# Cross-attention keys and values of five batches made ahead and reloaded from HBM images

### What does this kernel compute?

```python
o      = batch_norm(eight variants)                 # stored by the first part
tokens = sum_k softmax_k(q . o_k) * o_k             # per channel
x      = film(rmsnorm(tokens), q)
q,k,v  = rope(split(x @ qkv_w.T + qkv_b))           # 16 heads of 16
tokens = tokens + masked_attn(q, k, v) @ out_w.T + out_b          # self attention
src    = rmsnorm(fside)                             # depends on an input alone
cq     = rmsnorm(tokens) @ wq.T + bq
ck, cv = src @ wk.T + bk, src @ wv.T + bv
att    = masked_attn(cq, ck, cv) @ mha_out_w.T + mha_out_b        # cross attention
update = att * valid_rows
tokens = tokens + sigmoid([tokens, update] @ gate_w.T + gate_b) * update
g, val = split(rmsnorm(tokens) @ gu_w.T + gu_b)
out    = tokens + (silu(g) * val) @ down_w.T + down_b
```

### Which lines change?

The keys and values of batches 1 to 5 are made while batch 0 is worked on. Their five `fside` inputs are loaded at the start of the second part into tiles that are not yet in use, squared and summed by ScalarE, turned by TensorE and copied back by ScalarE, all before the first square of batch 0's tokens on ScalarE's list. Their 40 projections (ten units of four) take the places of `keep_clock` products in the self and the cross attention of batch 0 and the stretch between them; VectorE scales each unit (`ahead_out`) into a staging image in `hid`, which a transfer stores to HBM. In batches 1 to 5 two transfers load the image into `KX` and `VP[1]`, and `keys_and_values` and `kv_out` are left out of the self attention; nothing takes their places. The loop over batches 2 to 15 becomes two loops, of 4 and 10 rounds, and in the first of them the store of the output is issued behind the loads. Some semaphores are merged.

```diff
+AHEAD = 5
+IMAGE = NT * H * HP + NT * (H * VW + HP - VW)
+images = nc.dram_tensor("images", (AHEAD, P, IMAGE), F32).ap()
+src_ahead = (X3, tok2, tok2b, z, upd)
+srcT_ahead = (X3T, updT, res, th, val)
+staged = hid[:].rearrange("p m c -> p (m c)")
+KX_staged = staged[:, 0:NT * H * HP].rearrange("p (t h e) -> p t h e", t=NT, h=H)
+VP_staged = staged[:, NT * H * HP:IMAGE].rearrange("p (t w) -> p t w", t=NT)
+ms_ahead = sb2("ms_ahead", [P, AHEAD, NT])
+mse_ahead = sb2("mse_ahead", [P, AHEAD, NT])
...
         sp.wait_ge(res_ok, m + 2)
         sp.dma_start(tiles(out[m]), res[:]).then_inc(out_done, 16)
+    def store_image(m):
+        sp.wait_ge(ka_ok, 2 * m)
+        sp.wait_ge(kb_ok, m + 1 if m < AHEAD else m + 2)
+        sp.dma_start(images[m - 1], staged[:, 0:IMAGE]).then_inc(image_out, 16)
+    def load_keys(m):
+        sp.wait_ge(QKT_ps, at(m - 1, 8, 8))
+        sp.dma_start(KX[:].rearrange("p t h e -> p (t h e)"),
+                     images[m - 1][:, 0:NT * H * HP]).then_inc(images_in, 16)
+    def load_values(m):
+        sp.wait_ge(O_ps, at(m - 1, NG, 8))
+        sp.dma_start(VP[1][:].rearrange("p t w -> p (t w)"),
+                     images[m - 1][:, NT * H * HP:IMAGE]).then_inc(images_in, 16)
     sp.dma_start(src[:], tiles(d["fside"][0])).then_inc(src_in, 16)
+    for m in range(1, AHEAD + 1):
+        sp.dma_start(src_ahead[m - 1][:], tiles(d["fside"][m])).then_inc(rope_in, 16)
     sp.dma_start(rope_cos[:], tiles(d["t_cos"])).then_inc(rope_in, 16)
     sp.dma_start(rope_sin[:], tiles(d["t_sin"])).then_inc(rope_in, 16)
     load_q(1)
     load_o(1)
     load_src(1)
+    store_image(1)
     load_q(2)
+    store_image(2)
     load_o(2)
+    store_image(3)
+    sp.wait_ge(image_out, 16 * 3)
+    load_keys(1)
     load_src(2)
+    store_image(4)
+    store_image(5)
+    load_values(1)
     load_q(3)
     load_o(3)
-    with sp.Fori(0, B - 2) as r:
+    sp.wait_ge(image_out, 16 * AHEAD)
+    with sp.Fori(0, AHEAD - 1) as r:
+        load_keys(r + 2)
+        load_src(r + 3)
+        load_values(r + 2)
+        load_q(r + 4)
+        load_o(r + 4)
+        store(r)
+    with sp.Fori(AHEAD - 1, B - 2) as r:
         load_src(r + 3)
         store(r)
         load_q(r + 4)
...
     softmax_kernels(0)
     source_T(0)
     source_squares(0)
+    act.wait_ge(rope_in, 16 * (AHEAD + 2))
+    for m in range(AHEAD):
+        for tt in range(NT):
+            nc.scalar.activation((QK, QKr, QKc)[m // 2][:, m % 2, tt * L:(tt + 1) * L], src_ahead[m][:, tt, :], ACT.Square, scale=L ** -0.5,
+                                 accum_out=ms_ahead[:, m, tt:tt + 1]).then_inc(rstdA_ok, 1)
+    for m in range(AHEAD):
+        act.wait_ge(srcTA_ps, m + 1)
+        nc.scalar.activation(srcT_ahead[m][:].rearrange("p t c -> p (t c)"), ps[AHEAD_BANKS[m]],
+                             ACT.Copy).then_inc(srcTA_ok, 1)
     first_squares(0)
     first_norm_T(0)
     self_attention(0, tail=False)
...
             m = project(KV_BANKS[tt], part * L, tt, srcT, w_min, (1 + part) * L, L, (kt,))
         return m
-    def self_attention(n, tail=True, rest=True):
+    def project_ahead(u, steps):
+        m, tt = u // 2, u % 2
+        if 0 in steps and u:
+            pe.wait_ge(ka_ok, u)
+        for step in steps:
+            part, kt = divmod(step, NT)
+            k_ = project(FILL, part * L, tt, srcT_ahead[m], w_min, (1 + part) * L, L, (kt,))
+        if 3 in steps:
+            k_.then_inc(ka_ps, 1)
+    def self_attention(n, tail=True, rest=True, loaded=False):
         b, f = n - 1, n - 2
         pe.wait_ge(qp_ok, at(n, 2, 2))
-        pe.wait_ge(kb_ok, n + 1)
+        pe.wait_ge(kb_ok, 1 if isinstance(n, int) and n == 0 else n + AHEAD  if isinstance(n, int) else n + AHEAD + 1)
         if tail:
             pe.wait_ge(v_ok, n + 1)
         turn_heads(n, 0)
...
             pe.wait_ge(O_ok, at(b, NG, 8))
             if rest:
                 pe.wait_ge(hid_ok, at(f, MT, MT))
+            else:
+                pe.wait_ge(ka_ok, 2 * AHEAD)
             turn(FILL, O, OT_ps)
         if rest:
             down(f, range(7, 2 * MT), DOWN_BANK).then_inc(down_ps, 1)
         def fill(where, g=None):
             if not tail:
-                keep_clock(FILL, {"first banks": 0, "maxima": 4, "turned": 1, "first values": 0,
-                                  "first pair": 0 if g else 1, "second pair": 2, "last values": 1}[where])
+                if where == "maxima":
+                    project_ahead(0, range(4))
+                if (where, g) in (("turned", 0), ("first pair", 0)):
+                    keep_clock(6, 1)
+                if where == "second pair":
+                    project_ahead(1 + g, (0, 1, 2))
+                if where == "turned" and g >= 1:
+                    project_ahead(g, (3,))
+                if where == "last values":
+                    project_ahead(4, (3,))
             if where == "first banks":
                 pe.wait_ge(QKT_ok, at(n, NG, 2))
                 if rest:
...
                         m = project(FILL, tt * L, tt, OT, w_mout, 0, L)
                     m.then_inc(upd_ps, 1)
                     pe.wait_ge(srcT_ok, n + 1)
-                    keys_and_values(n, 0, (0, 1))
-            if (where, g) == ("turned", 0) and tail:
+                    if not loaded:
+                        keys_and_values(n, 0, (0, 1))
+            if (where, g) == ("turned", 0) and tail and not loaded:
                 keys_and_values(n, 0, (2,))
-            if where == "first values":
-                pe.wait_ge(kv_ok, at(n, 2, 1))
+            if where == "first values" and not loaded:
+                pe.wait_ge(kv_ok, at(product_of(n), 2, 1))
             if (where, g) == ("first pair", 0) and tail:
                 pe.wait_ge(upd_ok, at(b, 2, 2))
                 turn(FILL, upd, updT_ps)
-                keys_and_values(n, 0, (3,)).then_inc(kv_ps, 1)
+                if not loaded:
+                    keys_and_values(n, 0, (3,)).then_inc(kv_ps, 1)
             if (where, g) == ("second pair", 0) and tail:
                 pe.wait_ge(updT_ok, b + 1)
                 gate(b, 0, (0, 1, 2))
...
                 gate(b, 1, (3,)).then_inc(gate_ps, 1)
             if (where, g) == ("second pair", 2) and tail:
                 pe.wait_ge(z_ok, at(b, 2, 2))
-                keys_and_values(n, 1, (0, 1, 2))
-            if (where, g) == ("turned", 3) and tail:
+                if not loaded:
+                    keys_and_values(n, 1, (0, 1, 2))
+            if (where, g) == ("turned", 3) and tail and not loaded:
                 keys_and_values(n, 1, (3,)).then_inc(kv_ps, 1)
             if (where, g) == ("second pair", 3):
                 pe.wait_ge(src_in, at(n, 16, 32))
                 turn(SRC_BANK, src, srcT_ps)
         attention(n, 0, fill)
-    def between_attentions(n, tail=True):
+    def between_attentions(n, tail=True, loaded=False, rest=True):
         b = n - 1
         if tail:
...
         turn(4, O, OT_ps)
         if not tail:
             keep_clock(0, 1)
-        pe.wait_ge(kv_ok, at(n, 2, 2))
+        if loaded:
+            pe.wait_ge(images_in, at(n, 32, 0))
+            if rest:
+                pe.wait_ge(z_ok, at(n - 1, 2, 2))
+        else:
+            pe.wait_ge(kv_ok, at(product_of(n), 2, 2))
         if tail:
             pe.wait_ge(fold_ok, 2)
             gate_up(b, 0, GU_BANKS[0])
...
                 down(f, range(5, 7), DOWN_BANK)
         def fill(where, g=None):
-            if not rest and where in ("turned", "second pair", "last values") and (where, g) != ("turned", 0):
-                if (where, g) == ("second pair", 0):
-                    pe.wait_ge(v_ok, n + 1)
-                keep_clock(FILL, 2 if where == "second pair" else 1)
+            if not rest:
+                if where == "second pair":
+                    if g == 0:
+                        pe.wait_ge(v_ok, n + 1)
+                    project_ahead(6 + g, (0, 1, 2))
+                if where == "turned" and g >= 1:
+                    project_ahead(5 + g, (3,))
+                if where == "last values":
+                    project_ahead(9, (3,))
             if where == "maxima":
                 if rest:
                     pe.wait_ge(hid_ok, at(f, MT, 5))
+                else:
...
     pe.wait_ge(fold_ok, 1)
     for tt in range(NT):
         keys_and_values(0, tt, range(4)).then_inc(kv_ps, 1)
-    keep_clock(0, 12)
+    pe.wait_ge(rope_in, 16 * (AHEAD + 2))
+    for m in range(AHEAD):
+        turn(AHEAD_BANKS[m], src_ahead[m], srcTA_ps)
+    keep_clock(X_BANK, 7)
     pe.wait_ge(X1_ok, 1)
     turn(X_BANK, X, X1T_ps)
+    pe.wait_ge(srcTA_ok, AHEAD)
     keep_clock(0, 2)
     pe.wait_ge(X1T_ok, 1)
     pe.wait_ge(kv_ok, 2)
...
     self_attention(0, tail=False, rest=False)
     between_attentions(0, tail=False)
     cross_attention(0, rest=False)
-    self_attention(1, rest=False)
-    between_attentions(1)
-    with pe.Fori(0, B - 2) as r:
+    self_attention(1, rest=False, loaded=True)
```

(138 more changed lines are left out.)

12 lines of the change are left out of this document (5 added, 7 removed).

### What does the profiler show before the change?

How to read it: one execution, slowest core, us unless ns; L and a number is a source line. 1 busy time by engine, 2 the same in 40 slices (tenths; PEclk the granted TensorE clock), 3 DMA queues, 4 the chain that set the end, 5 groups by cost and what they waited for, 6 DMA issues and landing times.

```text
span 1630.6 us, 34224 instructions
## 1 busy us (share of the span) xinstructions
PE 1556.0 (95%) x12266; PEld 1103.6 (68%) x12266; DVE 1192.0 (73%) x2881; ACT 849.9 (52%) x1597; POOL 285.7 (18%) x463
## 2 busy tenths in 40 slices
PE   7999998999999999999999999999999999999988
PEld 6677766566666666666666666666666666666666
DVE  6799977777676767676767677767676777767653
ACT  5788863445454545454545454545445454545452
POOL 4677842101010101010101010101010000001010
PEclk9999999999999999999999999999999999999999
DMA  8344432201010101010101010101010101010100
GB/s 274 144 191 182 191 157 97 63 16 45 24 46 23 45 13 54 10 58 10 58 10 51 16 51 16 51 14 54 6 61 6 61 6 61 6 61 6 61 1 13
DMA packets 39714, 94.35 MB, mean 58 GB/s; under 512 B 4928, under 2 KB 20704, under 8 KB 39424
## 3 DMA queue, kind: packets, MB, share of 16 engines
q1 hardware_dynamic: 37152, 86.59, 15.4%
q0 software_dynamic: 2176, 7.22, 1.2%
q10 hardware_dynamic: 352, 0.09, 0.0%
HBM read 56.14 MB, written 37.75 MB: 58 GB/s over the span
## 4 chain that ended last, share of the span: by engine, by line
PE 69%; ACT 10%; DVE 4%; issue 2%; ACTq 0%; POOL 0%; DVEq 0%; POOLq 0%
PE bank L1299 17%; PE bank L1374 14%; PE bank L1279 13%; ACT Pt L1097 8%; PE bank L1385 6%; PE bank L1294 4%; PE bank L1393 4%; PE bank L1363 2%; PE bank L1322 2%; PE bank L1354 2%; PE bank L1288 2%; PE bank L1272 2%; ACT QKT L1085 1%; DVE dead L1677 1%; ACT th L1157 0%
## 5 line engine op out<-in xcount | busy, mean ns | idle before, releaser
L1097 ACT ACTIVATE Pt<-bank 128x1024 f32<-128x1024 f32 x256 | 262.0, 1024 | 229.4 <-PE bank L1299 229.4
L1299 PE MATMUL bank<-QKT 32*128 32x256 f32 x2048 | 289.9, 400 | 20.8 <-ACT Pt L1097 1.6
L1294 PE MATMUL bank<-QKT 32*128 32x256 f32 x2048 | 269.8, 400 | 2.5 <-ACT QKT L1085 2.5
L1299 PEld LDWEIGHTS bank<-QKT 32*128 32x128 f32 x2048 | 175.3, 184 | 141.9 <-ACT Pt L1097 66.8
L1374 PE MATMUL bank<-X3T,w_gu 128*128 128x256 f32 x1024 | 251.2, 384 | 0.7 <-ACT X3T L1150 0.7
L1374 PEld LDWEIGHTS bank<-X3T,w_gu 128*128 128x128 f32 x1024 | 186.4, 191 | 28.1 <-DVE VP L1743 4.6
L1767 DVE TENSOR_REDUCE QS<-bank 128x4 f32<-128x1024 f32 x128 | 155.2, 1223 | 52.5 <-PE bank L1294 50.9
L1767 DVE TENSOR_REDUCE QX<-bank 128x4 f32<-128x1024 f32 x128 | 153.8, 1221 | 47.6 <-PE bank L1294 46.8
L1011 POOL TENSOR_TENSOR rstd<-mse,mhalf 128x1 f32<-128x1 f32 x32 | 18.9, 606 | 906.9 <-DVE mse L1830 906.9
L1294 PEld LDWEIGHTS bank<-QKT 32*128 32x128 f32 x2048 | 165.1, 184 | 16.8 <-issue 10.4
L1090 ACT ACTIVATE QKT<-bank 128x256 f32<-128x256 f32 x128 | 49.1, 384 | 238.6 <-PE bank L1322 238.6
(11 more groups left out here) (272 smaller groups left out, 2750.1 us busy)
## 6 DMA issues: line engine op xcount, KB each, us to landing
o<-stored SPq DMA_DIRECT2D x68, 512.0 KB, 3.3
stored<-o SPq DMA_DIRECT2D x64, 512.0 KB, 2.6
src<-in_fside SPq DMA_DIRECT2D x17, 256.0 KB, 2.7
X<-in_x SPq DMA_DIRECT2D x16, 256.0 KB, 6.3
out_dram<-res SPq DMA_DIRECT2D x15, 256.0 KB, 2.2
qrow<-in_cond SPq DMA_DIRECT2D x17, 128.0 KB, 3.4
w_gu<-in_gu_wT POOLq DMA_DIRECT2D x1, 2048.0 KB, 12.9
w_down<-in_down_wT POOLq DMA_DIRECT2D x1, 1024.0 KB, 14.3
```

The lines of the kernel that those rows point to most:

```text
L1097: nc.scalar.activation(Pt[:, g % 2, 2 * pair:2 * pair + 2].rearrange("p j t c -> p (j t c)"), psum[:, 4 * 512:6 * 512], ACT.Exp).then_inc( ...
L1294: return nc.tensor.matmul(ps[j][:, qt * C:(qt + 1) * C], QKT[j * HP:(j + 1) * HP, g, qt * P:(qt + 1) * P], QKT[j * HP:(j + 1) * HP, g, C:2 ...
L1299: return nc.tensor.matmul(ps[4 + j % 2][:, kt * C:(kt + 1) * C], QKT[j * HP:(j + 1) * HP, g, C + kt * P:C + (kt + 1) * P], QKT[j * HP:(j + ...
```

### What were the times without the change?

| | before |
|---|---|
| median of three runs (lowest to highest) | 1633.82 us (1631.16 to 1635.35) |
| the profiled execution, its span | 1632.55 us, 1630.6 us |
| mean granted TensorE clock, share of full | 0.997 |
| TensorE busy | 1556.0 us, 95% |
| VectorE busy | 1192.0 us, 73% |
| ScalarE busy | 849.9 us, 52% |
| GpSimd busy | 285.7 us, 18% |
| chain that ended last: TensorE, ScalarE, VectorE | 69%, 10%, 4% |

### What did the forecast say?

TensorE was taken as busy for 95% of the span and carrying 69% of the chain that ended last. 1633.8 - 1.5 (removal) + 5 (work ahead of and in batch 0) gave about 1637 us, between 1627 and 1643.

### What happened to the run time?

Change in run time: +1.1%.

The changed kernel takes 1650.47 us, the median of four runs (1646.53 to 1660.40), against 1633.12 us of the kernel before (1631.16 to 1635.35): 17.35 us more, a ratio of 1.0111 with a 95% interval of 1.0091 to 1.0130 (of the two medians alone, 1.0106). The change makes the kernel slower.

What follows compares the result with a forecast made beforehand.

Steps and rivals of the forecast that it cites:

- the removed projections gain almost nothing, because they lie in waits: Self attention of batches 1 to 5: calls lie in holes left by other engines' waits; removal gives about 0.3 us per batch.
- what remains of the removal is then 1.5 us of gain in five batches: Batches 1 to 5: about 0.3 us gained in each by leaving out the projections, 1.5 us in all.
- the ways to the other side: Inputs land early and each batch's self attention returns about half of 3.4 us: near 1626 us; over 0.3% faster had 0.15.
- the work ahead of batch 0 costs about 5 us: ScalarE's squares and copies delay the tokens' first square about 3 us; extra calls and VectorE operations in batch 0 about 2.

### Why was the prediction wrong?

The main cause: in batches 1 to 5 the removed projections had kept TensorE busy while it waited for VectorE and ScalarE; without them it stood still for some 3.3 us per batch, in four of the five batches its granted clock fell from 2.4 to 1.2 GHz behind these holes, and the products that followed ran at about half speed (16 products with the values took 1.94 us instead of 1.07). Idle products of the same shape put back into the holes, with every image still stored and loaded, brought the kernel from 1650.5 to 1639.0 us; the projections left out of the kernel before, with nothing added, brought it from 1633.1 to 1648.05 us. Of the holes, those around the turn of the fourth group's maxima count: idle products there alone (four calls per batch) gave 1639.49 us, idle products in the first group's places alone 1649.1 us.

- *That the removed projections gain almost nothing, because they lie in waits.* Right, and more so than forecast. 0.3 us per batch were given to it; batch 4, which stayed at full clock, was 0.06 us faster (83.18 us from the turn of the update in its self attention to that of the next batch, 83.24 before). The turn of the maxima came when VectorE's reductions ended, as it had before.
- *That what remains of the removal is then 1.5 us of gain in five batches.* This is the step that failed: in place of 1.5 us of gain, batches 1 to 5 lost 11.4 us in the traced execution. It took the opened holes for free time on an engine whose pace stays the same. That TensorE would wait there (0.81, 0.47, 0.52, 1.01 and 0.47 us in batch 2) was foreseen; that the clock falls behind such holes was not. Each of the four batches with a stretch at half clock lost 2.5 to 3.8 us. Of these, the 2.6 us of batch 1 are not the removal's alone: with the projections left out and nothing added, the hole ahead of its first turn was 1.72 us and nothing was lost; with the work ahead of batch 0 as well it was 2.49 us (one trace of each). Of the ways to the other side only a gain was named. The kernel before had a warning of it in its own code: products of no use, in batch 0, in the same places.
- *That the work ahead of batch 0 costs about 5 us, 3 by a late first square and 2 in batch 0.* Near in the sum, by luck, since its two terms are off in opposite ways: 3.86 us are lost up to batch 1's turn of the update in the traced execution, 1.1 us by the square and 2.7 us after it. ScalarE's first square of the tokens came 1.1 us late and not 3: the inputs had landed at 256.07 us (257 was estimated), and the squares and copies took 6.4 us instead of 7.1. Of the rest, 1.4 us go by the end of batch 0's self attention (2.49 us late there) and 1.4 us up to batch 1's update. There VectorE's list is longer: its last division of batch 0 came at 349.25 us instead of 346.18, the last unit of the images stood behind it, and the dot products and maxima behind that ended late, so TensorE waited 2.49 us at batch 1's first turn, 0.82 us before (about half of the difference is the place of the removed projections: with idle products there it waited 1.59 us).

That wait in the timeline of the changed kernel, first VectorE's reductions, then TensorE's turn:

```profile
354.47 2.35 DVE L1925 TENSOR_REDUCE QS<-bank 128x4 f32<-128x1024 f32 x2
```

```profile
356.92 0.41 PE L1413 MATMUL bank<-eye,QS 128*128 128x128 f32 x2 [2.49 <-issue]
```

The reductions end at 356.82 us, and the turn starts 0.1 us later, though the profile names no releaser.

In the traced execution the 19.5 us by which the span grew are 3.9 us up to batch 1's turn of the update, 11.4 us in batches 1 to 5, 0.1 us in batches 6 to 14 and 4.2 us behind batch 15's turn of the update, where two more stretches at half clock lie. TensorE's products are the same there, and whether the change has a part in those 4.2 us stays open. By the medians, filling the holes gives back 11.5 us of 17.35; of the 5.9 us that stay, the trace of that kernel shows 4.4 us up to batch 1, and it is the shortest of its six executions.

That the forecast, too, was a slower kernel (1637 us) says nothing for it: it had the work ahead of batch 0 as the only loss, and the larger loss has another cause.

### What carries over to other kernels?

Work that fills the waits of TensorE is not a cost that its removal gives back: before it is moved, see what ends the wait behind it, and count the idle time that opens against the granted clock. A busy share of 95% can be made of such filling; here eight projections per batch gave nothing when removed, and four useless ones in the right place were worth 11 us (1639.49 us instead of 1650.47). When work is to be taken out of a hole, leave it empty only after a trace has shown the clock behind it; here the first group's holes of batches 2 to 5 could stay empty, and those around the fourth group's turn could not.

### What did the runs show of the hardware that was not expected?

The clock fell behind short holes. No hole around the fourth group's turn was longer than 1.05 us, and in batch 2 TensorE was busy for 6.84 of the 8 us from 452 to 460 us, ahead of the fall at about 461.6 us; the clock then stayed at 1.2 GHz for about 6.8 us, although TensorE was busy all that time. The Trainium skill, "TensorE: Matmul & The Clock Gate", section "A second HAM failure mode: psum-queue depth-cycling", tells of a kernel whose short, frequent idle times between groups of matmuls made the clock swing between its two levels. This case's trace agrees in so far as the clock fell behind holes of 1.01 and 0.47 us.

Where the idle time lay mattered more here than how much there was: with idle products at the fourth group's turn alone, 1.79 us of idle time in the first group of each of batches 2 to 5 left the clock at full; with idle products in the first group alone, about 1.5 us around the fourth group's turn brought it down in three of five batches. Why is not shown. Three more waits follow a little later in the same batch (0.34, 0.49 and 0.25 us in the kernel before, ahead of the products with the last values, the turn of the last values and the turn of the output), but they can't have set the fall off: in batch 2 of the changed kernel the clock fell at about 461.6 us, 0.8 us behind the second hole and ahead of all three. A rival that no run tested is that the kind of products counts and not the idle time: from 455.06 to 471.11 us batch 2 of the changed kernel has no projection, only turns and products of 32 rows or columns, while around the first group's holes there are projections up to 441.87 and products of the gate from 446.91 us. What filled the holes in these runs were products as large as the projections, so filling a hole and putting such a product there were never apart.

The fall is no fixed property of a list of instructions. Batch 4 of the changed kernel has the holes of batches 2, 3 and 5 and stayed at full clock; with idle products in the first group's places alone, batches 3 and 5 did. Behind the turn of the update in batch 15 all six kernels have the same products of TensorE, with the same waits up to the first fall, yet in two of the traces (of the kernel before, and with idle products in all the holes) the clock stayed at full in the last cross attention and in four it did not; those four lost 2.4 to 4.2 us there. What decides it stays open. It spreads the times of one kernel: with idle products at the third and fourth group's places alone, seven runs went from 1636.36 us at a mean granted clock of 0.997 to 1645.38 us at 0.991 (another took 1644.96 us at 0.989), and the changed kernel's four runs lie 13.9 us apart, twelve of the kernel before 4.05 us. It does not always: the four runs with the projections left out and nothing added lie 2.9 us apart.
